# exp(k) transposed by DMA instead of TensorE, with the context product 14 steps behind the logits

### What is the reference?

```python
# x: (8, 4096, 1024), weights 1024 x 1024
q = softmax(x @ Wq, axis=-1)
k = softmax(x @ Wk, axis=-2)              # over the 4096 rows
v = x @ Wv
ctx = einsum('bnd,bne->bde', k, v) * scale
y = einsum('bnd,bde->bne', q, ctx) / 1024
x = layernorm(x + y @ Wo + bo)
# then, with x_prev = x shifted by one row
r = sigmoid((mu_r * x + (1 - mu_r) * x_prev) @ W_r)
k_act = square(relu((mu_k * x + (1 - mu_k) * x_prev) @ W_k))
x = layernorm(x + r * (k_act @ W_v))
```

### Which lines change?

The transposes and their evictions leave TensorE and ScalarE. SyncE's queue issues one DMA transpose for each step, `kx` to `kn`, as soon as the exp of that step is done; `kn` has 16 buffers instead of two. G runs 14 steps behind K, also in the first window. The PSUM banks of K become four in rotation, and the factors `al` get a third buffer. On GpSimd's queue `xt` of window 1 is loaded ahead of `xn` of window 0; `xn` of window w - 1 is loaded behind `xt` of window w, and wavT and wo directly behind `xt` of window 2. The two scalings of VectorE at the stage's end move to the last steps.

```diff
+LAG = 14
-    kn = [bf(f"kn{i}", 184 + i, T) for i in range(2)]
+    kn = [bf(f"kn{i}", 184 + i, T) for i in range(16)]
-    al = [tiny(f"al{i}", 8) for i in range(2)]
+    al = [tiny(f"al{i}", 8) for i in range(3)]
     def k_bank(s):
-        return s if s < 8 else s % 2
+        return s if s < 8 else s % 4
...
     def sync_program(e):
+        def k_transpose(s):
+            e.wait_ge(kex, s + 1)
+            if s >= 16:
+                e.wait_ge(gmm, 2 * (s - 15))
+            e.dma_start_transpose(out=kn[s % 16][:].rearrange("p (t d) -> p t d", t=NT),
+                                  in_=kx[s % 8][:]).then_inc(ktr[s % 8], 16)
+        for s in range(16):
+            k_transpose(s)
...
+        for s in range(16, NS):
+            k_transpose(s)
...
     def gpsimd_program(e):
-        load_xn(0)
         load_xt(1)
+        load_xn(0)
...
         for w in range(2, NW):
             e.wait_ge(kmm, 8 * (w - 1))
             load_xt(w)
-            e.wait_ge(gmm, 16 * (w - 1))
-            load_xn(w)
             if w == 2:
                 load_w(wavT, wavT_h, l_wav)
                 load_w(wo, wo_h, l_wo)
-            elif w == 4:
+            else:
+                e.wait_ge(gmm, 16 * (w - 2))
+                load_xn(w - 1)
+            if w == 4:
                 load_w(wq, wq_h, l_wq)
                 load_w(wv2, wvT_h, l_wv2)
...
+        e.wait_ge(gmm, 16 * (NW - 2))
+        load_xn(NW - 1)
...
     def tensor_program(e):
         def k_step(s):
-            if s < 10:
-                e.wait_ge(tev, s - 1)
-            else:
-                e.wait_ge(kex, s - 1)
+            e.wait_ge(kex, s - 7 if s < 12 else s - 3)
...
-        def k_transpose(s):
-            for t in range(NT):
-                m = e.transpose(bank_bf(t_bank(s))[:, t * 128:(t + 1) * 128],
-                                kx[s % 8][:, t * 128:(t + 1) * 128], id_b[:])
-            m.then_inc(tmm, 1)
...
         def g_step(s):
-            e.wait_ge(tev, s + 1)
+            e.wait_ge(ktr[s % 8], 16 * (s // 8 + 1))
...
-        k_transpose(0)
-        for s in range(8):
-            if s < 7:
-                k_transpose(s + 1)
-            g_step(s)
-        for s in range(8, NS + 2):
+        for s in range(8, NS + LAG):
             if s == P_STEP:
                 p_product()
             if s < NS:
                 k_step(s)
-            if 9 <= s <= NS:
-                k_transpose(s - 1)
-            if s >= 10:
-                g_step(s - 2)
+            if s >= LAG:
+                g_step(s - LAG)
...
     def scalar_program(e):
         def k_exp(s):
             if s >= 8:
-                e.wait_ge(tmm, s - 7)
+                e.wait_ge(ktr[s % 8], 16 * (s // 8))
...
-        def k_evict(s):
-            e.activation(kn[s % 2][:], bank_bf(t_bank(s))[:, 0:T], ACT.Copy, bias=0.0,
-                         scale=1.0).then_inc(tev, 1)
...
     def vector_program(e):
-        for s in range(8, NS + 2):
+        for s in range(NS + LAG):
             if s < NS:
                 k_max(s)
-            if s >= 10:
-                g_add(s - 2)
+            if s >= LAG:
+                g_add(s - LAG)
```

More of the change, by code:

```diff
@@ L159, in build_nc @@
     alp = sem("alp")
-    tmm = sem("tmm")
-    tev = sem("tev")
+    ktr = [sem(f"ktr{i}") for i in range(8)]
     gmm = sem("gmm")
@@ L190, in k_bank @@
     def k_bank(s):
-        return s if s < 8 else s % 2
-    def t_bank(s):
-        return s % 2 if s < 8 else 2 + s % 2
+        return s if s < 8 else s % 4
     def sync_program(e):
@@ L209, in store @@
                             in_=xw[w % 3][:, t * D:(t + 1) * D]).then_inc(sto[w % 3], 16)
-        e.wait_ge(kmm, 16)
+        def k_transpose(s):
[6 more added lines that the diff above has]
+            k_transpose(s)
         e.dma_start(out=mur[:], in_=mur_h.rearrange("(c p) -> p c", p=128),
@@ L253, in gpsimd_program @@
                         ).then_inc(l_first[i], 16)
+        load_xt(1)
         load_xn(0)
-        load_xt(1)
         e.memset(id_b[:], 1.0).then_inc(ini, 1)
@@ L369, in g_step @@
                 e.wait_ge(l_xn[w % 2], 16 * (w // 2 + 1))
-            e.wait_ge(tev, s + 1)
-            if s in (P_STEP - 2, P_STEP - 1):
-                e.wait_ge(pev, 14 if s == P_STEP - 2 else 16)
+            e.wait_ge(ktr[s % 8], 16 * (s // 8 + 1))
+            if s in (P_STEP - LAG, P_STEP - LAG + 1):
+                e.wait_ge(pev, 16)
             elif s >= 2:
@@ L378, in g_step @@
                 for t in range(NT):
-                    m = e.matmul(bank(4 + 2 * (s % 2) + h), kn[s % 2][:, t * 128:(t + 1) * 128],
+                    m = e.matmul(bank(4 + 2 * (s % 2) + h), kn[s % 16][:, t * 128:(t + 1) * 128],
                                  xn[w % 2][:, t * D + 512 * h:t * D + 512 * (h + 1)],
@@ L388, in p_product @@
                 r, h = q // 2, q % 2
-                if q < 4:
-                    e.wait_ge(gac, 2 * (P_STEP - 3) if q < 2 else 2 * (P_STEP - 2))
-                else:
+                if q == 0:
+                    e.wait_ge(gac, 2 * (P_STEP - LAG))
+                elif q >= 4:
                     e.wait_ge(pev, q - 3)
@@ L441, in q_tile @@
                     e.wait_ge(l_wq, 16)
-                    e.wait_ge(tev, NS)
+                    e.wait_ge(kex, NS)
                 else:
@@ L464, in q_transpose @@
             n = NT * w + t
+            if n == 0:
+                e.wait_ge(ini, 5)
             e.wait_ge(qex, n + 1)
@@ L629, in k_exp @@
             if w:
-                e.activation(al[w % 2][:, c:c + 1], nm[:, s - 8:s - 7], ACT.Exp,
+                e.activation(al[w % 3][:, c:c + 1], nm[:, s - 8:s - 7], ACT.Exp,
                              bias=nm[:, s:s + 1], scale=-1.0).then_inc(alp, 1)
-        def k_evict(s):
-            e.wait_ge(tmm, s + 1)
-            if s >= 2:
-                e.wait_ge(gmm, 2 * (s - 1))
-            e.activation(kn[s % 2][:], bank_bf(t_bank(s))[:, 0:T], ACT.Copy, bias=0.0,
-                         scale=1.0).then_inc(tev, 1)
         def p_evict():
@@ L737, in r_tanh @@
                          scale=0.5).then_inc(thv, 1)
[L739 to L743, removed]
+        for s in range(NS):
             if s == P_STEP:
                 p_evict()
[L746 to L749, removed]
+            k_exp(s)
         e.wait_ge(siv, 1)
@@ L817, in g_add @@
                 else:
-                    e.scalar_tensor_tensor(g, g, al[w % 2][:, c:c + 1], b, ALU.mult,
+                    e.scalar_tensor_tensor(g, g, al[w % 3][:, c:c + 1], b, ALU.mult,
                                            ALU.add).then_inc(gac, 1)
@@ L828, in sum_window @@
             e.wait_ge(vsa, 2 * w - 1)
-            e.tensor_tensor(sacc[:], sacc[:], al[w % 2][:], ALU.mult).then_inc(vsa, 1)
+            e.tensor_tensor(sacc[:], sacc[:], al[w % 3][:], ALU.mult).then_inc(vsa, 1)
             e.wait_ge(vsa, 2 * w)
@@ L966, in vector_program @@
                 e.wait_ge(kmm, NS)
-                g_scale(1)
-                g_scale(3)
+            if s in (NS + LAG - 6, NS + LAG - 4):
+                g_scale(s - (NS + LAG - 6) + 1)
         g_scale(5)
```

### What did one profiled run look like?

One profiled execution on the slowest core, in us unless ns is written; L12 is line 12 of the kernel. 1 busy time (PEld: TensorE's weight loads), 2 busy tenths in 40 slices (PEclk: granted clock), 3 DMA queues, 4 the chain that ended last, 5 costly groups with the idle time before them and its releaser, 6 DMA issues.

```text
span 963.3 us, 14276 instructions; the slowest of 8 cores (961.7 to 963.3 us)
## 1 busy us (share of the span) xinstructions
PE 904.5 (94%) x4672; PEld 438.2 (45%) x4672; DVE 581.0 (60%) x972; ACT 407.2 (42%) x857; POOL 138.1 (14%) x126
## 2 busy tenths in 40 slices
PE   5699999999998998899989999998998998999995
PEld 1244444444444544455445444444544544544442
DVE  0366660566664255767487478568748748766754
ACT  0334443444445206454534625525434452536442
POOL 5010010010000704000040122104104004000000
PEclk9799999999999999999999999999999999999998
DMA  9979997599505423000610530340180070002022
GB/s 130 150 106 161 122 152 121 80 139 146 63 14 151 77 79 44 1 1 1 167 53 1 129 91 1 52 168 1 12 208 1 1 188 32 1 1 88 1 88 88
DMA packets 39880, 74.86 MB, mean 78 GB/s; under 512 B 3840, under 2 KB 20224, under 8 KB 39808
## 3 DMA queue, kind: packets, MB, share of 16 engines
q0 software_dynamic: 28368, 39.85, 30.4%
q1 hardware_dynamic: 11440, 34.09, 10.7%
HBM read 97.00 MB, written 16.78 MB: 118 GB/s over the span
## 4 chain that ended last, share of the span: by engine, by line
PE 86%; DVE 4%; issue 4%; DMA 2%; ACT 2%; POOL 1%; ACTq 0%; DVEq 0%; POOLq 0%
PE pd L379 11%; PE pd L458 11%; PE pd L533 11%; PE pd L504 11%; PE pd L554 10%; PE pd L351 10%; PE pd L567 10%; PE pd L519 3%; PE pd L430 3%; PE pd L394 3%; DMA wk_sb<-wk 2%; PE pd L362 1%; PE pd L476 1%; DVE xw L894 1%; DVE xk L907 1%
## 5 line engine op out<-in xcount | busy, mean ns | idle before, releaser
L379 PE MATMUL pd<-xn,kn 128*128 128x512 bf16 x512 | 122.1, 383 | 4.2 <-ACT kn L637 4.2
L554 PE MATMUL pd<-wr_sb,xr 128*128 128x512 bf16 x512 | 123.7, 385 | 0.0
L567 PE MATMUL pd<-wv_sb,ka 128*128 128x512 bf16 x512 | 120.9, 379 | 0.0
L458 PE MATMUL pd<-wq_sb,xq 128*128 128x512 bf16 x512 | 114.4, 379 | 1.0 <-DVE xw L868 1.0
L533 PE MATMUL pd<-xk,wk_sb 128*128 128x512 bf16 x512 | 112.8, 379 | 1.8 <-DVE xk L907 1.8
L504 PE MATMUL pd<-m_sb,qT 128*128 128x512 bf16 x512 | 112.8, 379 | 1.3 <-DVE m_sb L845 1.3
L351 PE MATMUL pd<-xt,wk_sb 128*128 128x512 bf16 x448 | 105.7, 379 | 0.0
L736 ACT ACTIVATE th<-pd 128x512 f32<-128x512 f32 x64 | 38.5, 601 | 133.5 <-PE pd L554 132.1
L818 DVE SCALAR_TENSOR_TENSOR g_acc<-g_acc,al,pd 128x512 f32<-128x512 f32 x112 | 83.5, 747 | 14.8 <-PE pd L379 1.7
L295 POOL TENSOR_TENSOR xw<-xw,bo_b 128x1024 f32<-128x1024 f32 x32 | 78.7, 2489 | 69.7 <-DMA xw<-x 53.2
L801 DVE TENSOR_REDUCE nmt<-pd 128x1 f32<-128x512 f32 x56 | 38.7, 692 | 80.3 <-PE pd L351 80.3
(11 more groups left out here) (82 smaller groups left out, 1044.1 us busy)
## 6 DMA issues: line engine op xcount, KB each, us to landing
xw<-x SPq DMA_DIRECT2D x32, 512.0 KB, 6.6
out<-xw SPq DMA_DIRECT2D x32, 512.0 KB, 3.6
xn<-x POOLq DMA_DIRECT2D x8, 1024.0 KB, 12.2
xq<-xT POOLq DMA_DIRECT2D x8, 1024.0 KB, 12.2
xt<-xT POOLq DMA_DIRECT2D x7, 1024.0 KB, 21.4
wk_sb<-wk POOLq DMA_DIRECT2D x8, 256.0 KB, 14.2
wavT_sb<-wavT POOLq DMA_DIRECT2D x1, 2048.0 KB, 23.1
wo_sb<-wo POOLq DMA_DIRECT2D x1, 2048.0 KB, 35.0
```

What stands on the lines that cost most here:

```text
L379: m = e.matmul(bank(4 + 2 * (s % 2) + h), kn[s % 2][:, t * 128:(t + 1) * 128], xn[w % 2][:, t * D + 512 * h:t * D + 512 * (h + 1)], start= ...
L458: m = e.matmul(bank(b + h), xq[:, i * T + 128 * t:i * T + 128 * (t + 1)], wq[:, i * D + 512 * h:i * D + 512 * (h + 1)], start=(i == 0), st ...
L554: m = e.matmul(bank(4 + j % 2), xr[w % 2][:, k * T + 128 * t:k * T + 128 * (t + 1)], wr[:, k * D + 512 * h:k * D + 512 * (h + 1)], start=( ...
L567: m = e.matmul(bank(6 + j % 2), ka[:, k * T + 128 * t:k * T + 128 * (t + 1)], wv2[:, k * D + 512 * h:k * D + 512 * (h + 1)], start=(k == 0 ...
```

### How long did it take before?

| | |
|---|---|
| median of 3 runs | 967.57 us (967.47 to 969.48) |
| profiled execution | 964.93 us, its span 963.3 us |
| TensorE matmul busy | 904.5 us (94%) |
| VectorE busy | 581.0 us (60%) |
| ScalarE busy | 407.2 us (42%) |
| GpSimd's DMA queue | 39.85 MB, 30.4% of 16 engines' span |
| TensorE's waits for DMA in all | 13.7 us, all for the first weights |

### What did the forecast say?

TensorE was taken to set the K/G stage's time; 967.6 less 14.7 (transposes) less 1 (opening) plus 6 (waits for x') gave about 958 us, range 945 to 985.

### Did it help?

Change in run time: +1.9%.

The changed kernel took 986.46 us (median of 4 runs, 984.36 to 990.89) against 968.53 us before (median of 4): a ratio of 1.019, 95% interval 1.0151 to 1.0229. It is slower by about 18 us; 958 us had been predicted, with a range of 945 to 985. A median here is over all runs of a kernel, while the ratios leave out runs in which one half of the chip worked at a lower clock, so a ratio is not the quotient of the two medians.

What follows compares the result with a forecast made beforehand.

Steps and rivals of the forecast that it cites:

- TensorE sets the time of the stage and 14.7 us of transposes go: K/G stage: TensorE sets the 3.68 us step; removing 64 groups of transposes at 0.23 us saves 14.7 us.
- The 1 us that was to be gained at the opening: Before the first G matmul at 40.10 us: of about 6 us idle, the sum counted 1 us won.
- the busy DMA engines cost 4 to 8 us of waits for x' and nothing else: Before window 3 of x': transposes on already full DMA engines, charged 4 to 8 us of waits, nothing at the end.
- transposes of 4.2 us each would pace G all the way to about 980 us: Rival, from 35 us on: 64 x 4.2 = 269 us, G ends near 304, not 293; about 980 us; slower given 0.35.
- window 3 of x' lands near 88 us and is wanted near 86: K/G stage: twelve MiB queued up to there, wavT and wo ahead; waits of 4 to 8 us charged.
- G runs 14 steps behind K: K/G stage: window 3 of x' wanted near 86 us instead of 115; fourteen bare G steps cover VectorE's additions at the end.

### Why was the prediction wrong?

It forecast 958 us (945 to 985) and the kernel took 986.5: the wrong side. In what follows K is the matmuls of the logits, whose exp goes to `kx`, G the context product of the transposed `kn`, x' the transposed x (`xt`) that K reads, and wavT and wo are the two weights whose product is computed inside the stage.

The main cause is that the change puts more work on the 16 DMA engines just where they are already full, mostly up to about 100 us. It does so twice. On the slowest core, which is the time measured, the two shares are about equal: the 64 DMA transposes cost 7 to 9 us net of what they save, and the 4 MiB of wavT and wo, moved ahead of window 3 of x', cost 8 to 10 us. With the transposes put back on TensorE and those two weights loaded later, lag and buffers kept, the kernel took 969.3 us (ratio to the kernel before 1.0007); with only the transposes put back 980.2 us (1.0113); with only the weights later 979.0 us (1.0103); with both as in the change 1.019. On the mean of the eight cores the early weights weigh more (8.4 and 9.4 us) than the transposes (3.4 and 2.4 us), whose cost lies largely in cores that drift apart.

- **That TensorE sets the time of the stage and 14.7 us of transposes go: right, where nothing stalls.** A step went from 3.68 to 3.46 us. The 1 us that was to be gained at the opening did not come: the second stretch of matmuls starts at 40.1 us before and 40.5 after. From there to the last G matmul the stage grew from 251.4 to 269.1 us (291.5 - 40.1; 309.6 - 40.5). With 62 groups of transposes of 0.23 us gone in it, some 32 us were lost inside.
- **That the busy DMA engines cost 4 to 8 us of waits for x' and nothing else: this is the step that failed.** The sum had no price for a transpose held up by loads, although it said that they share the engines. Of the 32 us, 17.7 are K's waits for exp, which waits for a transpose to free `kx`, and 4.0 a wait for x' at 255 us; 1.2 are waits for VectorE. A further 8 us went in matmuls at the lower clock: 32 of them took 9.42 us at 40.5 us and 7.07 us at 309.8, and 8 of them 3.57 us behind the wait at 255 us instead of 1.89. The granted clock was 0.75 and 0.73 of 2.4 GHz from 30 to 50 us (0.82 and 0.84 before), 0.83 from 50 to 60 and 0.83 again from 80 to 90, where the kernel before had 1.00 from 50 us on. That price of each stall, matmuls at 1.2 GHz after it, was missing from the sum altogether.
- **That, on the other side, transposes of 4.2 us each would pace G all the way to about 980 us: the right mechanism in the wrong place and shape.** Beside the loads one transpose was done every 4.5 to 7.5 us, against 3.45 us for a step; with the large loads taken out the median from issue to landing fell from 10.6 to 2.5 us, K stalled on them once, and the kernel took 960.8 us (one run). So it is not a property of the transpose but of its company. And it was K that stalled, not G: 8 buffers `kx` between exp and the transposes filled up, while the 16 buffers `kn` and the lag stood behind the bottleneck. That this rival named about 980 us is partly luck, since it had nearly the whole loss in the transposes and named no cost of the place of the weights.
- **That window 3 of x' lands near 88 us and is wanted near 86, for 4 to 8 us of waits: the wait was of that size, both times came later, and the kernel after hides it.** With only the transposes put back on TensorE every core waited for it, 3.0 to 8.3 us; on the slowest it was wanted at 95.6 us and landed at 103.6. In the kernel after it landed on the slowest core at about 97 us (issued 71.4, 25.5 us to land) and K, held back by the transposes, had no need of it sooner; there the early weights show in K's waits for exp, 14.1 to 19.9 us over the cores against 4.6 to 9.6 with only the weights later.
- **That G runs 14 steps behind K.** It costs nothing by itself (1.0007 with TensorE's transposes and the weights later), but it lets K reach window 3 of x' sooner: with TensorE's transposes and the weights early, G 8 steps behind K instead of 14 gave back 0.6% (1.0054 against 1.0113).

The Trainium skill, page "DMA: Bandwidth & Descriptors", section "Rules for kernel authors", says that DMAs issued from different engines all run on the same 16 DMA engines and interleave. The trace agrees, with its 10.6 us beside the loads and 2.5 us without them.

### What carries over to other kernels?

Moving work from a busy engine to DMA is paid for in the slices where DMA is full, not in the span's average (in the kernel before, the engines' mean share was above 1.0 from 60 to 100 us and zero from 280 to 300; a share above 1.0 can only be if the times of packets overlap). Ask of each such transfer how often it is needed there and which buffer it frees, since buffers behind it do not help the engine in front of it. A queue served in order is a list of deadlines: a load wanted at 125 us that stands ahead of one wanted at 95 us costs what it takes to move. And a stall has a second price in the lower clock of the matmuls after it, to be read from rows of the same kernel.

### What did the runs show of the hardware that had not been expected?

**The transposes lost much to the loads, and the loads less to the transposes.** In the first full stretch wo landed at 90.1 us with the DMA transposes (issued 37.1, 53.0 us to land) and at 90.7 us with TensorE's (35.0 and 55.7), where the 512 KB of `bo` ran beside it from 63.5 us on. Later the loads did lose. Window 7 of x', behind the same loads of its queue, took 32.2 us to land on the slowest core and 22.7 with only the transposes put back on TensorE (24.3 to 32.2 us over the eight cores, against 21.9 to 25.8); it is the load that K waits 4.0 us for at 255 us.

**The size of a transpose.** The hardware queue has 46256 packets after and 11440 before, so a transpose of 128 KB has 544, or 34 for each of the 16 engines, in packets under 512 B. Its queue's share went from 10.7% of 963.3 us to 16.5% of 985.6 us on 16 engines; divided by the 34816 new packets that is 27 ns for one. With the large loads taken out the share was 15.2% of 959.2 us, or 20 ns for one. A packet of the loads takes 153 ns (27.6% of 985.6 us on 16 engines over 28368). If an engine serves the two queues packet by packet, a transpose beside loads takes 34 x (27 + 153) = 6.1 us, an estimate that fits the 4.5 to 7.5 us seen; alone it would be 34 x 20 = 0.7 us of transfer, of the 2.5 us from issue to landing. These are rough, since the packets' times overlap (the share was 1.26 from 50 to 60 us). The order of service was not tried by itself, so this stays argued.

**The rate of a transpose.** By these estimates 128 KB in 0.7 us of all engines is some 190 GB/s, and 6 us beside loads is some 20 GB/s; the 2.5 us from issue to landing alone make some 50 GB/s. The Trainium skill, page "Advanced Engine Details and Errata", section "X-Bar Transpose (TRN2)", expects 350 to 400 GB/s; for tiles of this size in this kernel the measurement decides, and it lies below.

**The issue itself blocks.** SyncE's instruction for one transpose lasted 1.2 to 10.8 us, median 1.8, and most of the long ones fall beside the loads; with the large loads taken out the median was 1.2 us. The view of the transposes issued in three stretches of the kernel after (50 to 70, 200 to 250 and 250 to 290 us):

```profile
L212 SPq DMA_TRANSPOSE kn<-kx x5: 1536/6096/10814, 46.5 to 69.9; - x5
...
DMA to landing us min/median/max: 20.7/23.2/28.1
```

```profile
L212 SPq DMA_TRANSPOSE kn<-kx x11: 1315/4919/7666, 199.6 to 247.5; - x11
...
DMA to landing us min/median/max: 14.1/18.2/22.9
```

```profile
L212 SPq DMA_TRANSPOSE kn<-kx x14: 1173/1256/5319, 247.5 to 285.8; - x14
...
DMA to landing us min/median/max: 2.4/4.7/14.1
```

The stretches are named by their bounds, and the rows show when the first and the last issue in them started. In the second stretch the transposes are nearly as slow as in the first, one every 4.8 us (11 from 199.6 to 247.5 us). Exp waits for them three times there, 13.3 us in all, yet K does not wait for exp, which fits transposes that had caught up before these loads came; that was not tried by itself.
